# The NOT stage of a recommendation tower: when the row gathers are issued relative to the four DMA transposes, and a third gather buffer

**Trace summary.** The page is one execution under the profiler, slowest core; times in us unless marked ns, Lnnn a source line. Parts: engine busy times, 40 slices in busy tenths (PEclk is TensorE's granted clock), DMA queues, the critical chain, the costliest instruction groups (busy, mean ns, idle before and its releaser), DMA issues.

```text
span 2142.6 us, 25983 instructions
## 1 busy us (share of the span) xinstructions
PE 2075.6 (97%) x9184; PEld 929.5 (43%) x9184; DVE 1022.6 (48%) x1299; ACT 543.3 (25%) x642; POOL 640.7 (30%) x601
## 2 busy tenths in 40 slices
PE   8998999999999997989999999999999999999999
PEld 3443444444444443434444444444444444444444
DVE  8756646757666535357356534735652111211112
ACT  3642313313223211222132122212212112111112
POOL 0113322233222321544365345536431110101101
PEclk9999999999999998999999999999999999999999
DMA  8457576486575798677487467738866540815406
GB/s 339 113 154 204 189 216 196 148 243 197 178 203 190 235 171 248 183 154 158 108 165 161 79 144 156 164 101 175 206 198 222 98 112 20 170 39 98 111 20 108
DMA packets 417176, 341.37 MB, mean 159 GB/s; under 512 B 363560, under 2 KB 363944, under 8 KB 409148
## 3 DMA queue, kind: packets, MB, share of 16 engines
q1 hardware_dynamic: 333180, 169.43, 35.6%
q0 software_dynamic: 78336, 146.97, 23.8%
q10 hardware_dynamic: 5568, 23.76, 3.0%
HBM read 348.26 MB, written 50.43 MB: 186 GB/s over the span
## 4 chain that ended last, share of the span: by engine, by line
PE 57%; DMA 22%; DVE 10%; issue 7%; ACT 2%; POOL 1%; SPq 0%; POOLq 0%; DVEq 0%; ACTq 0%
PE mm L649 51%; DMA side<-in_table,stage 10%; DMA rows<-in_table,stage 6%; PE mm L663 4%; DMA Wt<-t_rows,stage 3%; DVE piece L1192 3%; DVE part_max L1192 1%; PE tl L781 1%; DVE few L1192 1%; DMA Wt<-in_table,stage 1%; DVE X L1374 1%; DMA X<-in_w2ta 1%; DVE Wt L1345 1%; DMA X<-halves 1%; DVE Hb L1328 0%
## 5 line engine op out<-in xcount | busy, mean ns | idle before, releaser
L649 PE MATMUL mm<-X,W 128*128 128x512 f16 x5952 | 1294.6, 380 | 18.8 <-DMA X<-halves 9.6
L649 PEld LDWEIGHTS mm<-X,W 128*128 128x128 f16 x5952 | 582.7, 98 | 730.3 <-issue 31.3
L649 PE MATMUL mm<-W,Hb 128*128 128x512 f16 x1536 | 341.7, 385 | 26.1 <-ACT acc L953 15.8
L469 POOL DMA_INDIRECT rows<-in_table,stage x160 | 174.5, 1090 | 438.2 <-DVE X L1287 160.6
L649 PEld LDWEIGHTS mm<-W,Hb 128*128 128x128 f16 x1536 | 151.2, 99 | 215.2 <-ACT acc L953 17.7
L1328 DVE TENSOR_TENSOR Hb<-tmp,Hb 128x512 f16<-128x512 f32 x128 | 88.3, 691 | 297.3 <-ACT tmp L1034 281.5
L469 POOL DMA_INDIRECT side<-in_table,stage x128 | 150.5, 1176 | 235.4 <-DVE piece L1192 195.5
L649 PE MATMUL mm<-Hb,Fw 128*128 128x512 f16 x768 | 169.2, 379 | 1.1 <-DVE Hb L1508 1.1
L1192 DVE TENSOR_REDUCE piece<-side 128x1 f32<-128x1024 f32 x56 | 68.2, 1219 | 191.2 <-DMA side<-in_table,stage 190.9
L1345 DVE SCALAR_TENSOR_TENSOR Wt<-rows,few,Wt 128x1024 f32<-128x1024 f32 x80 | 102.6, 1283 | 97.2 <-DMA rows<-in_table,stage 94.5
L953 ACT ACTIVATE acc<-mm 128x512 f32<-128x512 f32 x64 | 38.2, 597 | 390.1 <-DVE mm L1415 390.1
(11 more groups left out here) (192 smaller groups left out, 1381.8 us busy)
## 6 DMA issues: line engine op xcount, KB each, us to landing
X<-in_pair_w SPq DMA_DIRECT2D x16, 1024.0 KB, 9.7
pair_split<-X SPq DMA_DIRECT2D x16, 1024.0 KB
t_rows<-acc ACTq DMA_DIRECT2D x32, 512.0 KB
W<-pair_split SPq DMA_DIRECT2D x16, 1024.0 KB, 8.5
W<-in_wn SPq DMA_DIRECT2D x2, 4096.0 KB, 19.5
Wt<-b_row POOLq DMA_DIRECT2D x16, 512.0 KB
rem_split<-rows SPq DMA_DIRECT2D x12, 512.0 KB, 5.2
X<-in_w2ta SPq DMA_DIRECT2D x8, 512.0 KB, 13.2
```

Source lines behind the costliest of these rows:

```text
L469: return pool.indirect_dma_start(dst, None, source, bass.IndirectOffsetOnAxis(ap=index, axis=0), bounds_check=bound, oob_is_err=False)
L649: last = pe.matmul(bank, a(pa), b(pb), start=(n == 0), stop=(n == 3 * len(pairs) - 1 and not more))
```

**Starting point.**

| | before |
|---|---|
| median of 3 runs | 2141.01 us (2124.56 to 2148.34) |
| profiled execution: its own time | 2144.35 us |
| profiled execution: span | 2142.6 us |
| PE busy | 2075.6 us (97%) |
| DVE busy | 1022.6 us (48%) |
| ACT busy | 543.3 us (25%) |
| POOL busy | 640.7 us (30%) |
| mean granted TensorE clock | 0.988 of full |
| NOT stage (110 to 880 us): PE busy | 733.56 of 770 us, clock 0.98 |

**Computes.**

```python
e = jnp.stack([tbl_0[ids[:, 0]], ..., tbl_7[ids[:, 7]]], axis=1)      # 2048 x 8 x 1024, fp32
x_not = e[:, [2, 3], :]
t = tanh(relu(x_not @ Wn1 + bn1) @ Wn2 + bn2)                         # 1024 -> 1024 -> 1024
iv = e.at[:, [2, 3], :].set(t)
and_out = relu(concat(iv[:, 0 or 2], iv[:, 1 or 3]) @ Wa1 + ba1) @ Wa2 + ba2     # two pairs, 2048 -> 1024 -> 1024
or_out = relu(concat(iv[:, 4], iv[:, 5]) @ Wo1 + bo1) @ Wo2 + bo2                # one pair
z = (and_out.sum(1) + or_out.sum(1) + iv[:, 6] + iv[:, 7]) / 5
h = relu(concat(z, dense_ctx) @ W_top1 + b_top1)
y = relu(h @ W_top2 + b_top2) @ W_top3
```

**Modification.** In each half block except the very last, four more `look`s than before go ahead of the next rows; then GpSimd waits until the fourth of the four transposes has landed, and only then gathers the four tiles of next rows and the remaining nine `look`s. The `see`s follow in two lots: seven in the first five groups of the first layer, nine from group 3 of the second layer on. A third gather buffer (the tile `halves`, free in this stage) lets three gathers be open. The four transposes are issued one after the other, with the store and the second load of weights behind them rather than between them. The steps of the second weight slice move later by two or three groups. The last half block of the last block keeps its order, with three buffers.

```diff
-SEEN_FIRST = [(0,), (1,), (2,), (), (), (), (3,), (4,)]
-SEEN_SECOND = [(5,), (6, 7), (8,), (9, 10), (11,), (12, 13), (14,), (15,)]
+SEEN_RING = 3
+SEEN_IN = [len(range(q, SEEN, SEEN_RING)) for q in range(SEEN_RING)]
+SEEN_FIRST = [(0,), (1, 2), (3,), (4, 5), (6,), (), (), ()]
+SEEN_SECOND = [(), (), (), (7,), (8, 9), (10, 11), (12, 13), (14, 15)]
+LAST_FIRST = [(0,), (1,), (2,), (), (), (), (3,), (4,)]
+LAST_SECOND = [(5,), (6, 7), (8,), (9, 10), (11,), (12, 13), (14,), (15,)]
...
-        seen = [rows[:, 1, :], side_row]
+        seen = [rows[:, 1, :], side_row, halves[:, :].bitcast(fp32)]
...
             def step_turns(i, j):
                 job_load(i, 2 * j)
-                turn_next(i, j, 0)
+                for t in range(RT):
+                    turn_next(i, j, t)
                 job_store(i, 2 * j)
                 job_load(i, 2 * j + 1)
-                for t in range(1, RT):
-                    turn_next(i, j, t)
                 job_store(i, 2 * j + 1)
...
-                        hold(seen_done, i * SEEN + max(n, 1))
+                        hold(seen_done, i * SEEN + max(n - 1, 1))
...
-                    look(3)
-                    look(4)
+                    for k in range(3, 5 if last and j == 1 else 7):
+                        look(k)
...
-                    next_rows(0)
-                    look(5)
-                    next_rows(1)
-                    look(6)
-                    next_rows(2)
...
-                    over_partitions(X_JOB + 1, 1, asked + 3 - (1 if last and j == 1 else 0), i, 3 * NOTS)
-                    if not (last and j == 1):
-                        next_rows(3)
+                    else:
+                        hold(turned_not[RT - 1], i * (16 * NOTS) + 16 * (j + 2))
+                        for t in range(RT):
+                            next_rows(t)
+                        look(7)
+                        over_partitions(X_JOB + 1, 1, asked + 3, i, 3 * NOTS)
+                        at = 8
...
-                        if bt == (2 if final else 1):
+                        if bt == 2:
                             job(i, 2 * j + 1)
...
+            dve.wait_ge(turned_not[2], 16)
             for v in seen:
                 step(V.memset(v, 0.0))
...
-                        for k in SEEN_FIRST[m]:
+                        for k in (LAST_FIRST if final else SEEN_FIRST)[m]:
                             see(i, j * (SEEN // NOTS) + k)
...
-                            for k in SEEN_SECOND[n]:
+                            for k in (LAST_SECOND if final else SEEN_SECOND)[n]:
                                 see(i, j * (SEEN // NOTS) + k)
-                            if n == (2 if final else 0):
+                            if n == (2 if final else 3):
                                 job_max(2 * j + 1)
...
-                            if n == (4 if final else 2):
+                            if n == 4:
                                 job_scale(2 * j + 1)
-                            if n == (6 if final else 4):
+                            if n == 6:
                                 job_rest(2 * j + 1)
```

More of the change, by code:

```diff
@@ L263, in build @@
         not_in = [sem(f"not_in{s}") for s in range(RT)]
-        seen_in = [sem(f"seen_in{s}") for s in range(2)]
+        seen_in = [sem(f"seen_in{s}") for s in range(SEEN_RING)]
         seen_done = sem("seen_done")
@@ L510, in look @@
                         t, f = n // F, n % F
-                        hold(seen_done, i * SEEN + max(n, 1))
-                        gather(seen[n % 2], table, ALL_ROWS - 1,
-                               stage[:, 0, t, C_ALL + f:C_ALL + f + 1]).then_inc(seen_in[n % 2], 16)
+                        hold(seen_done, i * SEEN + max(n - 1, 1))
+                        gather(seen[n % SEEN_RING], table, ALL_ROWS - 1,
+                               stage[:, 0, t, C_ALL + f:C_ALL + f + 1]).then_inc(seen_in[n % SEEN_RING], 16)
                     def next_rows(t):
@@ L539, in not_block @@
                         over_partitions(X_ROW, 1, asked + 2, i, 3 * NOTS)
-                    next_rows(0)
-                    look(5)
-                    next_rows(1)
-                    look(6)
-                    next_rows(2)
                     if last and j == 1:
-                        next_rows(3)
+                        for t in range(RT):
+                            next_rows(t)
+                            if t < 2:
+                                look(5 + t)
                         for s in range(2):
@@ L554, in not_block @@
                         first_fresh(3)
-                    over_partitions(X_JOB + 1, 1, asked + 3 - (1 if last and j == 1 else 0), i, 3 * NOTS)
-                    if not (last and j == 1):
-                        next_rows(3)
+                        over_partitions(X_JOB + 1, 1, asked + 2, i, 3 * NOTS)
+                        at = 9
+                    else:
+                        hold(turned_not[RT - 1], i * (16 * NOTS) + 16 * (j + 2))
+                        for t in range(RT):
+                            next_rows(t)
+                        look(7)
+                        over_partitions(X_JOB + 1, 1, asked + 3, i, 3 * NOTS)
+                        at = 8
                     if last and j == 0:
@@ L562, in not_block @@
                             first_fresh(t)
-                            look(7 + t)
-                    for k in range(7 + ((RT, 2)[j] if last else 0), SEEN // NOTS):
+                            look(at + t)
+                        at += RT
+                    for k in range(at, SEEN // NOTS):
                         look(k)
@@ L1330, in see @@
             def see(i, n):
-                dve.wait_ge(seen_in[n % 2], i * (16 * SEEN // 2) + 16 * (n // 2 + 1))
+                q = n % SEEN_RING
+                dve.wait_ge(seen_in[q], i * (16 * SEEN_IN[q]) + 16 * (n // SEEN_RING + 1))
                 largest(col(piece, n % (SEEN // NOTS)) if n % (SEEN // NOTS) < 15 else col(field_run, 1),
-                        seen[n % 2]).then_inc(seen_done, 1)
+                        seen[q]).then_inc(seen_done, 1)
             def part(i, p):
```

**Effect.** The kernel now needs 1.2% more time.

The kernel after takes 2166.29 us (median of 5 runs, 2161.44 to 2174.39) against 2147.28 us for the kernel before in the same comparison (5 runs, 2124.56 to 2148.69). The ratio is 1.0121, with a 95% interval of 1.0079 to 1.0164: slower.

What follows compares the result with a forecast made beforehand. TensorE was taken to bound the kernel, so only its own idle time could be won. Stalls of the middle half blocks -11, third buffer -3, first half block +4: about -10 us, so 2131 us, range 2110 to 2154.

Steps and rivals of the forecast that it cites:

- The failed step: Steady half blocks: VectorE, freed of late gathers, should carry the three more maxima of 1.22 us; no loss counted there.
- to shrink by some 2.7 us: Middle half blocks: TensorE's waits for low halves were to fall by some 2.7 us, within the gain of about 11 us.
- The rival named in the prediction: Seven half blocks: crowded maxima delay low halves 3.7 us each, again in clock, less 14 us: near 2165 us; slower 0.16.
- 14 us won: The forecast gains: about 11 us from stalls of the middle half blocks and perhaps 3 us in the last half block.
- PE's own idle time was the quantity to count: Whole kernel, NOT stage too: TensorE bounds it, so only its own idle time there can be won.
- The waits for tanh that the late gathers caused in the middle half blocks: Middle half blocks: the 3.64 us stall with 2.7 us of clock behind it, and 2.2 us of smaller tanh waits, should go.
- the 3 us forecast: Last half block: the third buffer lets two gathers start earlier, worth perhaps 3 us.
- the 4 us forecast: First half block: VectorE has no slack, three more maxima precede its last low half; TensorE loses about 4 us more.
- keeping gathers from transposes pays: NOT stage: keeping gathers apart from transposes should remove TensorE's stalls of the middle half blocks, together about 11 us.
- the 20.18 us of three transposes: Where gathers and transposes overlap, three transposes take 20.18 us while one alone took 1.77 us.

**Why the prediction was wrong.**

**The failed step.** It was said that VectorE, freed of late gathers, would carry the maxima crowded into the first layer of the steady half blocks. It did not: PE's waits for low halves rose from 10.3 to 43.6 us, in all seven half blocks that have the new order, not in the first alone. In the six steady ones they were to shrink by some 2.7 us and rose from 2.7 to 31.2 us. This is the main cause of the slower kernel: with nothing but three of the seven maxima moved behind the last low half, the waits fell to 24.3 us and the time to 2142.68 us, a ratio to the kernel before of 1.0025 (0.9989 to 1.0060) in place of 1.0121 (1.0079 to 1.0164), some 20 us.

**Why VectorE had no room.** The time freed of late gathers lay in groups 0 to 2 of the second layer, where its list now had no maxima: in one half block it idles there up to 4.42 us at a time, and then 7.40 us for the first of the late gathers. The nine maxima left over came so late that it began the low halves 14.3 us after PE had begun the layer, little better than the 16.4 us before (404.95 against 388.51 us in the trace of the kernel before). From the first low half to the last it then took 34.9 instead of 27.8 us: 3.3 us more work and 4.2 us more waiting for gathers.

**A second cost was not seen.** The change also moved the second weight slice later, so that its 1 MB store and the next 1 MB load ran beside the first gathers of the next half block. Made alone in the kernel before, that move raised the waits for gathers among the low halves to 3.4 to 5.8 us (from 0 to 3.5) and PE's waits for low halves to 17.1 us, but left the time where it was, 1.0021 (0.9979 to 1.0062). So the move costs nothing that shows while only four maxima stand there, and with seven the low halves miss their date. The seven maxima with the weights at their old place were not run. How the loss divides is open: cutting the weight traffic to an eighth in the kernel after took the waits from 43.6 to 19.2 us and the ratio to 1.0007 (0.9976 to 1.0038), but it also let VectorE begin the low halves earlier, and the same cut made the kernel before 1.49% slower, so it is no clean measure.

**The rival named in the prediction was right on the place and on half of the mechanism:** it said that the seven maxima make the low halves late in each of the seven half blocks, near 2165 us. The longer waits for gathers it did not have, and that its number is so close is chance. Its terms were 26 us of waits, as much again in lost clock, and 14 us won, which from 2141 us is 2179 us and not 2165. Measured in the two traces, the waits for low halves grew by 33.3 us, PE's busy time by 10.4 us, and 14.3 us of waits for tanh were won.

**What held.** PE's own idle time was the quantity to count. The waits for tanh that the late gathers caused in the middle half blocks, 5.8 us, are all gone. In the last half block, which keeps its order and gets the third buffer, the waits for tanh went from 19.1 (11.61 + 6.33 + 1.20) to 10.6 us, more than the 3 us forecast; no run has the buffer alone. In the first half block the waits for low halves grew from 7.7 to 12.4 us, near the 4 us forecast. And keeping gathers from transposes pays: with GpSimd's wait taken out of the kernel after, four transposes took up to 30.4 instead of 11.4 us and the ratio went from 1.0121 to 1.0312 (1.0243 to 1.0382). The prediction read the 20.18 us of three transposes as the price of the overlap alone; some 6.5 us of it is VectorE's pace in feeding them: they start at 260.47 us, and the last input is ready only at 267.01 us.

**What to carry to other kernels.**

Work that is threaded into an engine's program must be counted ahead of each date, not per block: add up what stands in program order before the result that the bottleneck takes first, and compare it with the time until then. When a wait is shortened, look at which stretch becomes free, and put the work there; the three maxima that cost some 20 us in one place cost nothing that showed in the idle groups behind it. And when a transfer's place changes, look up what else is in flight at its new place.

**What was not expected of the hardware.**

DMA transposes share badly with gathers. Four took 11.4 to 11.9 us with the gathers held back, and 18.4 to 30.4 us without; in the kernel before, three took 18.7 to 21.4 us, and 17.1 to 40.5 us with an eighth of the weight traffic. The Trainium skill, "DMA: Bandwidth & Descriptors", Rules for kernel authors, says that a transpose next to ordinary DMAs needs nothing; that is said of correctness, and these runs show that it can need time. Less weight traffic also made the kernel before slower, 1.0149 (1.0079 to 1.0218). Bytes alone did not decide there; the transfers also ran at other times, but that this is the cause was not shown.
